# One written table orders the items of a step, in place of an order worked out by a greedy rule

### What does this kernel compute?

```python
# attention, 16 heads of 8 channels, batch by batch
q, k, v = split(x @ w_attn + b_attn)
att = where(causal, q @ k.T / sqrt(8), -inf)
z   = sort(att)                              # sparsemax over each row of keys
tau = (cumsum(z)[k - 1] - 1) / k             # k: size of the support
att = maximum(att - tau, 0)
x   = layernorm(x + (att @ v) @ w_proj + b_proj)
# mixture of experts: 8 routed (top 2 of softmax scores + bias) and one shared
y_e = (silu(x @ w1[e]) * (x @ w3[e])) @ w2[e]
out = layernorm(x + shared(x) + sum of gate_e * y_e over the two chosen)
```

### What does the change do?

The class with the estimated times and the loops of the greedy rule are removed. Three texts take their place: one for the start, one for a step and one for the end. The text for a step names kinds of items, with how many times each comes, and it is read seven times; a kind whose batch does not exist in a step is skipped. Every batch still has the same items with the same instructions. The text for the end keeps the items of the last batches in a written order. TensorE gets one more wait: the first "transposed" item of a batch now waits until ScalarE has read all "up" results of the experts before it, since it can now stand ahead of their last "down". The diff, cut to its core (most of the removed lines and the middle of the text for the end are left out):

```diff
-class Order:
...
+AHEAD = dict(scores=1, sort=1, up=-2, down=-2, copy_out=-2, turn_out=-2, sum_out=-2, scale_out=-2,
+                    residual=-1, scale_x1=-1, turn_x1=-1, logits=-1, route=-1, softmax=-1, turn_gates=-1,
+                    project_x=2, project_qk=2, project_v=2, second_parts=2, load_stacks=2)
+
+
+HEAD = """
+    project_x:0 project_qk:0*2 project_v:0 second_parts:0 load_stacks:0 scores:0*3 project_x:1
+    scores:0*2 project_qk:1 scores:0*2 project_qk:1 scores:0*2 project_v:1 scores:0*3 second_parts:1
+    scores:0*52 sort:0 load_stacks:1
+"""
+STEP = """
+    up*3 down*2 up*2 down*2 up down up*2 down up down up count_short down residual up flags down up
+    scores fix down up down scores up scores turn_tau scores down scores up scores down scores*2 up
+    scores*2 down up scores*3 down scores up scores down scores*2 transposed down scores pad_v scores*2
+    down scale_x1 scores copy_out transposed scores transposed turn_out sum_out transposed turn_x1
+    scores transposed scores*2 transposed mask logits transposed*2 route scores*2 transposed mask route
+    scores transposed softmax times_v scores*2 route transposed route transposed route times_v
+    transposed scores transposed mask route scores transposed scale_out scores project_x scores*2 route
+    scores times_v mask transposed load_residual scores*2 transposed project_qk scores transposed
+    route*2 transposed scores times_v scores route mask transposed scores*2 transposed route scores
+    route mask route project_qk scores*2 transposed times_v transposed scores*2 transposed mask scores
+    route bias_residual times_v transposed*2 scores*3 transposed route project_v transposed scores
+    transposed route scores*4 mask times_v transposed mask route*2 scores*2 second_parts transposed
+    scores transposed times_v route scores transposed scores*2 transposed*2 scores times_v mask
+    transposed*2 sort transposed*2 mask turn_gates transposed times_v mask times_v*2 copy_y load_stacks
+    project_y
+"""
+END = """
+    up:5*3 down:5 up:5 down:5 up:5 down:5 up:5 down:5 up:5 down:5 up:5 down:5 residual:6 count_short:7
+    flags:7 up:5 down:5 fix:7 turn_tau:7 scale_x1:6 up:5 down:5 up:5 down:5 up:5 down:5 turn_x1:6 up:5
+    down:5 up:5 down:5 pad_v:7 load_residual:7 bias_residual:7 transposed:7 logits:6 route:6
...
+"""
+STEPS = (STEP, STEP, STEP, STEP, STEP, STEP, STEP)
 
 
 def schedule():
 
 
...
+    blocks = [(g, block) for g in range(4) for block in range(3)]
+    tiles = [(g,) + tile for g in range(4) for tile in tiles_of_transposed(g)]
+    args = dict(scores=[(r,) for r in range(ROWSETS)], up=[(j,) for j in range(TILES)],
+                down=[(j,) for j in range(TILES)], route=[(step,) for step in range(ROUTE)],
+                project_qk=[(0,), (1,)], mask=blocks, times_v=blocks,
+                transposed=[(n,) + tile for n, tile in enumerate(tiles)])
+    items, taken = [], {}
+
+    def take(word, s):
+        kind, _, times = word.partition("*")
+        kind, _, batch = kind.partition(":")
+        n = int(batch) if batch else s + AHEAD.get(kind, 0)
+        for _ in range(int(times or 1)):
+            if 0 <= n < B:
+                k = taken[kind, n] = taken.get((kind, n), -1) + 1
+                items.append((kind, BATCHES[n]) + args.get(kind, [()])[k])
+
+    for word in HEAD.split():
+        take(word, None)
+    for s, step in enumerate(STEPS):
+        for word in step.split():
+            take(word, s)
+    for word in END.split():
+        take(word, None)
+    return items
 
 
 def program(nc, x, w_attn, b_attn, w_proj, b_proj, router_w, expert_bias, w1, w2, w3, sw1, sw2, sw3, out):
@@ -829,6 +642,8 @@
                 p = b.p
                 if n == 0:
                     pe.wait_ge(tau_rows, 48 * b.n + 48)
+                if n == 0 and b.n > 1:
+                    pe.wait_ge(up_act, 2 * TILES * min(b.n - 1, TAIL))
                 if n == 1 and b.n > 1:
                     pe.wait_ge(o_copied, min(b.n - 1, TAIL))
 
```

More of the change, by code:

```diff
@@ L29 @@
 TAIL = B - 3
[L30 to L37, removed]
 NORM = 2
@@ L140, in schedule @@
-def schedule():
[L143 to L306, removed]
-    for _ in chosen:
-        pass
-    for _ in expert:
-        pass
-    add("copy_out", f)
-    add("turn_out", f)
-    expert = experts(b)
-    next(expert)
-    next(expert)
-    add("sum_out", f)
-    next(expert)
-    next(expert)
-    add("scale_out", f)
-    for _ in expert:
-        pass
-    add("copy_out", b)
-    add("turn_out", b)
-    add("sum_out", b)
-    add("scale_out", b)
-    return order.items
@@ new lines @@
+"""
[3 more added lines that the diff above has]
+    down:5 up:5 down:5 pad_v:7 load_residual:7 bias_residual:7 transposed:7 logits:6 route:6
+    transposed:7 route:6 softmax:6 route:6*2 up:5 down:5 transposed:7 route:6*4 transposed:7 mask:7
+    route:6*4 transposed:7 route:6*4 up:5 down:5 transposed:7 route:6*3 turn_gates:6 transposed:7*2
+    times_v:7 mask:7 up:5 down:5 transposed:7*2 mask:7 transposed:7 up:5 down:5 transposed:7 times_v:7
+    transposed:7*2 times_v:7 mask:7 down:5 transposed:7*3 down:5 copy_out:5 transposed:7 times_v:7
+    mask:7 transposed:7*2 mask:7 transposed:7 up:6 transposed:7 times_v:7 transposed:7*2 times_v:7
+    mask:7 transposed:7*3 up:6 transposed:7 times_v:7 mask:7 transposed:7*2 mask:7 transposed:7 up:6
+    down:6 transposed:7 times_v:7 transposed:7*2 times_v:7 mask:7 up:6 down:6 transposed:7*3 up:6 down:6
+    transposed:7 times_v:7 mask:7 transposed:7*2 mask:7 times_v:7*2 copy_y:7 project_y:7 up:6 down:6
+    residual:7 up:6 down:6 up:6 down:6 scale_x1:7 turn_out:5 sum_out:5 up:6 down:6 up:6 down:6 up:6
+    down:6 turn_x1:7 scale_out:5 up:6 down:6 logits:7 up:6 down:6 route:7*2 softmax:7 route:7*5 up:6
+    down:6 route:7*6 up:6 down:6 route:7*6 up:6 down:6 turn_gates:7 up:6 down:6 up:6 down:6*3 copy_out:6
+    turn_out:6 up:7*2 sum_out:6 up:7 down:7 up:7 down:7 scale_out:6 up:7 down:7 up:7 down:7 up:7 down:7
+    up:7 down:7 up:7 down:7 up:7 down:7 up:7 down:7 up:7 down:7 up:7 down:7 up:7 down:7 up:7 down:7 up:7
+    down:7 up:7 down:7 up:7 down:7*3 copy_out:7 turn_out:7 sum_out:7 scale_out:7
```

### What does the profiler show before the change?

How to read it: one execution, slowest core, us unless ns; L and a number is a source line. 1 busy time by engine, 2 the same in 40 slices (tenths; PEclk the granted TensorE clock), 3 DMA queues, 4 the chain that set the end, 5 groups by cost and what they waited for, 6 DMA issues and landing times. The chain is left out here.

```text
span 838.6 us, 12781 instructions
## 1 busy us (share of the span) xinstructions
PE 616.7 (74%) x3780; PEld 358.3 (43%) x3781; DVE 622.4 (74%) x2537; ACT 372.4 (44%) x817; POOL 404.0 (48%) x555
## 2 busy tenths in 40 slices
PE   3473089539876897689778977888658984798785
PEld 1231034215444543464356435644436342545574
DVE  7299777995896689978996889688956989302422
ACT  2100036314742475347534763376315751675543
POOL 4110023321458544984478446844765338734433
PEclk9955559755989899999989998999988998889988
DMA  6230000120041002300230023002300020020030
GB/s 176 83 108 0 0 16 14 54 75 14 15 170 31 17 26 107 108 16 27 102 113 17 26 103 113 16 14 92 124 1 16 15 102 0 16 102 1 13 113 13
DMA packets 41627, 45.51 MB, mean 54 GB/s; under 512 B 4561, under 2 KB 39505, under 8 KB 39505
## 3 DMA queue, kind: packets, MB, share of 16 engines
q1 hardware_dynamic: 41552, 44.65, 16.0%
HBM read 23.14 MB, written 2.23 MB: 30 GB/s over the span
## 5 line engine op out<-in xcount | busy, mean ns | idle before, releaser
L1066 DVE MAX8 top<-s_ps 128x8 f32<-128x64 f32 (+4 forms) x1920 | 312.2, 235 | 79.5 <-PE s_ps L795 77.7
L981 ACT ACTIVATE p_t<-t_ps 128x512 f32<-128x512 f32 x307 | 174.1, 597 | 82.3 <-PE t_ps L844 78.3
L793 PE MATMUL s_ps<-k_st,q_st 72*128 72x128 bf16 (+3 forms) x512 | 153.5, 341 | 32.9 <-DMA k_st<-parts 16.0
L704 POOL TENSOR_SCALAR_AFFINE_SELECT p_t<-p_t 128x512 f32<-128x512 f32 x128 | 97.8, 779 | 144.2 <-ACT p_t L981 143.8
L747 POOL TENSOR_TENSOR hid<-hid,gate 128x256 f32<-128x256 f32 x128 | 109.8, 859 | 46.3 <-DVE hid L1248 38.7
L844 PE MATMUL t_ps<-q_st,k_st 75*128 75x512 bf16 (+2 forms) x491 | 117.5, 315 | 10.8 <-ACT p_t L981 8.3
L733 POOL TENSOR_TENSOR hid<-silu,lin 128x256 f32<-128x256 f32 x108 | 100.5, 931 | 48.9 <-ACT lin L1010 48.4
L795 PE MATMUL s_ps<-mask_q,ident 128*128 128x128 bf16 x512 | 114.7, 242 | 0.0
L857 PE MATMUL y_ps<-p_t,v_pad 128*32 128x512 f32 (+3 forms) x1024 | 95.7, 473 | 19.1 <-POOL p_t L704 18.9
L793 PEld LDWEIGHTS s_ps<-k_st,q_st 72*128 72x128 bf16 x512 | 53.1, 104 | 122.6 <-DVE top L1066 83.1
L914 PE MATMUL t_ps<-hid,wd 128*128 128x256 f32 x180 | 59.9, 415 | 31.5 <-POOL hid L747 30.8
(11 more groups left out here) (147 smaller groups left out, 1047.8 us busy)
## 6 DMA issues: line engine op xcount, KB each, us to landing
gate<-gates_t SPq DMA_DIRECT2D x16, 1024.0 KB, 5.8
q_st<-parts SPq DMA_DIRECT2D x72, 128.0 KB
k_st<-parts SPq DMA_DIRECT2D x72, 128.0 KB
x_in<-in_L_attn_x SPq DMA_DIRECT2D x8, 256.0 KB, 2.7
x_res<-in_L_attn_x SPq DMA_DIRECT2D x8, 256.0 KB, 3.0
out<-f_summed SPq DMA_DIRECT2D x8, 256.0 KB, 2.2
wu<-in_L_ffn_w SPq DMA_DIRECT2D x1, 512.0 KB, 6.0
wv<-in_L_ffn_w SPq DMA_DIRECT2D x1, 512.0 KB, 6.8
```

Source lines behind the costliest of these rows:

```text
L704: last = nc.gpsimd.affine_select(out=on_diagonal, in_=on_diagonal, compare_op=ALU.is_ge, fill=0.0, base=0, pattern=[[0, 4], [1, P]], chann ...
L793: nc.tensor.matmul(bank[:, 0:w], q_st[p][0:KROWS, h * T + qt * P:h * T + qt * P + P], k_st[p][0:KROWS, h * T:h * T + w], start=True, stop= ...
L981: nc.scalar.activation(dst, src, ACT.Relu).then_inc(p_ready, 1)
L1066: last = nc.vector.max(top[:, r, k, :], s_ps[(b.n * ROWSETS + r) % SBANKS][:, k:w:count])
```

### How fast was the old version?

| | |
|---|---|
| time, median of 3 runs | 838.66 us (838.04 to 838.76) |
| the profiled execution's own time | 840.6 us |
| its span | 838.6 us |
| PE busy | 616.7 us, 74% |
| DVE busy | 622.4 us, 74% |
| ACT busy | 372.4 us, 44% |
| POOL busy | 404.0 us, 48% |
| scores on DVE (MAX8, 1920 instructions) | 312.2 us |
| DMA, 16 queues' share in q1 | 16.0% |

### What happened to the run time?

Run time went down by 3.6%.

The kernel takes 807.68 us (median of 4 runs, 807.25 to 810.04) against 838.71 us before (4 runs). The ratio is 0.9636, with a 95% interval of 0.9616 to 0.9656: 31.0 us less. The profiled execution has a span of 805.3 us, before 838.6 us.

The account below looks back on a forecast made before the run. VectorE was taken to set the pace, its busy time a floor. About 4 us for each of four full steps gave 16 us; 838.7 - 16 + 1.5 is 824 us, 8 times in 10 between 808 and 839.

Parts of the forecast that it names:

- VectorE sets the pace: Full step, sort to sort: VectorE busy 78.2 of 91.0 us, TensorE 73.9; VectorE's busy time stays as a floor.
- the remaining waits for scores may only change places, and I count nothing for them: VectorE's other waits for score tiles in a full step: no gain counted.
- The term of the front: Sum of an earlier short-row count and work ahead of turn_tau: about 4 us for a full step.
- The two places in it: TensorE's late short-row count (3 us taken back) and its standing for the threshold (1 to 1.5 us).
- The wait ahead of the flags: After the sort, VectorE idles 4.0 us for TensorE's short-row count; an earlier count takes back 3 us.
- The other place: TensorE stands 1.53 us for the threshold; scores and expert items between fix and turn_tau give back 1 to 1.5 us.
- The 4.0 us: VectorE's one wait ahead of the flags, part of its 12.8 us idle; 3 us of it taken back.
- four full steps: Steps counted for the gain: about 4 us each, about 16 us in all.
- 1.5 us for the first two steps: First steps have no experts to move; an order not fitted to them may cost 1 or 2 us.
- The end is as before: The kernel's end: no change expected.
- the added wait on ScalarE: The wait the change adds on ScalarE should be met when it is reached.
- The way to the other side: Gates turned after the sort: experts late, GpSimd stalls, VectorE starves early, about 845 us; slower by over 0.2% had 0.16.

### Why was the prediction wrong: the right sign from the wrong half of the step?

I forecast 824 us, with 808 to 839 as the range: 14.7 us less. Measured were 807.68 us, 31.0 us less. The size was off by more than a factor of two. That the direction was right was luck, since the half of the step from which I took it makes the kernel slower when it is changed alone.

In what follows a step runs from one sort's start to the next (numbered 0 to 6), its front is what stands ahead of its first transposed item (the sort stage is the part of it in which the sort runs), and its attention stage is the rest. Lengths of stages are those of step 4 where no other is named.

**The main cause of the gain is the order of the attention items.** With the old order in front and the new order from the first transposed item on, the kernel took 823.7 us (two runs at 815.1 and 818.8, two at 828.5 and 828.6) against 839.7 us on the same chip. In the profile of the run at 815.1 us the seven steps lost 23.0 of the 30.5 us that they lose under the whole change. The attention stage of a full step fell from 38.1 to 34.0 us at the full clock, and VectorE's waits for score tiles in it from 4.6 to 0.8 us. With the new order in front alone the kernel took 848.7 us, 9.0 us more than before. The prediction had this half in one clause, "the remaining waits for scores may only change places, and I count nothing for them". That is the term that failed.

**"VectorE sets the pace" was read from the mean of a whole step, and from too long a stretch.** The rows gave VectorE as busy 78.2 of 91.0 us and TensorE 73.9, but that stretch runs 4 us into the next sort. From one sort's start to the next it is 73.9 and 71.7 of 86.7 us, so VectorE leads by 2.2 us and not by 4.3. In the attention stage alone TensorE was busy 34.1 of 38.1 us and VectorE 33.3. There both are nearly full, and a wait of TensorE reaches the stage: with its 0.9 us wait for the gates taken away, the stage was 0.8 us shorter. TensorE's 3.8 us of waits in that stage were there to read: 1.4 us for ScalarE's relu tiles, 1.2 us for score banks, 0.9 us for the gates, 0.3 us for the experts' output copy. The new order leaves 1.1 us of them, and TensorE also does 1.4 us less work there, part of it because one times_v item now stands behind the last scores item, in the shadow of the sort. Of the 4.1 us, three pieces were tried one on top of the other: turning the gates behind the sort took 0.8 us off the stage, the times_v item 0.7 us, an earlier scale_out 0.3 us. The other 2.3 us were not separated. Putting one score item ahead of each times_v, the simplest story of an empty queue, took off 0.6 us at the full clock, and made the kernel slower (847.4 us).

**The term of the front, 4 us a full step, was mis-sized.** Over the whole step it measured as nothing: with the new attention order, steps 3 to 5 took 81.6 to 82.6 us under the old front and 82.1 to 82.5 us under the new one. Part of that is the clock. In steps 3 and 4 of the new kernel the attention stage took 36.9 us at a granted clock of 0.95, in steps 2 and 5 35.4 us at 1.00. An estimate for the new order with the clock full throughout is the front of step 4, 45.2 us, and that 35.4, which is 80.6 us; with the old front and a full clock it was 81.6. That is 1.0 us and not 4.

The two places in it, one by one. The wait ahead of the flags, of which I took back 3 us, did go (4.0 to 0 us). But in the same step VectorE then waited 2.4 us for score tiles and for the threshold between the sort's end and the turning of tau, in place of 0.3, and the sort stage grew from 27.3 to 28.6 us. So from the sort's start to the turning of tau the step took 36.5 us before and 36.2 after, with more items ahead of that turning in the list. The other place, TensorE standing for the threshold, I had at 1 to 1.5 us. Turning tau directly behind fix again brings that wait back, and costs 1.3 us between the sort's end and the first transposed item. Yet the full steps came to 81.9 us and the kernel to 810.4 us, because in that kernel the attention stage kept the full clock in steps 3 and 4 and gave 1.5 us back. Whether the place of turn_tau has to do with that was not tried.

**The 4.0 us were also read from a step with a slowed clock.** The kernel before runs the same list in steps 3 and 4. TensorE waited as long in both, and then ran the first expert matmuls at different speeds. First step 3, then step 4:

```profile
331.09 1.07 PE L857 MATMUL y_ps<-p_t,v_pad 128*32 128x384 f32 x16 [2.43 <-POOL p_t L704]
...
335.00 0.60 PE L905 MATMUL work<-x_t,wu 128*128 128x256 f32 x2
...
416.77 1.07 PE L857 MATMUL y_ps<-p_t,v_pad 128*32 128x384 f32 x16 [2.44 <-POOL p_t L704]
...
421.76 1.06 PE L905 MATMUL work<-x_t,wu 128*128 128x256 f32 x2
```

The granted clock of these rows is 1.00 and 0.50: a pair that takes 0.60 us at 2.4 GHz takes 1.06 us at 1.2 GHz. The granted clock of the sort stage was 1.00 in step 3 and 0.88 in step 4, the count came 3.4 or 5.7 us after the sort, and the flags' wait was 1.8 or 4.0 us. By the Trainium skill, page "TensorE: Matmul & The Clock Gate", section "What's actually happening", the engine has just these two speeds and takes the slower one after it has stood idle; the rows agree on the two speeds, and on a fall behind waits, though the same waits did not always bring it. In the new order the wait for the masks at that place is 1.3 us instead of 2.4, and the sort stage kept the full clock in four of the five steps with experts, in the kernel before in one of five.

The 2.2 us between the two waits were not worth 2.2 us either. Step 4 was only 1.0 us longer than step 3 (86.7 and 85.7 us), because its sort took 27.3 us and not 28.6. Three instructions of the sort on VectorE were 0.4 us shorter each in step 4. One of them, first in step 3 and then in step 4:

```profile
338.91 1.10 DVE L1083 TENSOR_TENSOR m_b<-m_a 128x512 f32<-128x512 f32 x1
...
424.19 0.69 DVE L1083 TENSOR_TENSOR m_b<-m_a 128x512 f32<-128x512 f32 x1
```

In step 3 GpSimd's first expert instruction had begun at 336.80 us, ahead of this one; in step 4 it began at 424.44 us, behind it. Experts that come earlier make the count come earlier, and in these rows the sort longer.

**Smaller terms.** I counted four full steps; a fifth, the last, has experts ahead of the count as well. I added 1.5 us for the first two steps, which have no experts; they became 7.4 us shorter, and 7.0 us with the new attention order alone. Not all of that is order: in the kernel that only turned the gates later, step 0 has exactly the old list and took 76.9 us against 78.6, with a granted clock of 0.86 in its attention stage against 0.82. In step 1 the attention stage fell from 43.2 to 39.3 us at nearly the same clock (0.80 and 0.81). "The end is as before" held (157.0 against 156.7 us), and the added wait on ScalarE cost nothing: TensorE was not idle ahead of the first transposed item in any step. The way to the other side, gates that come too late once they are turned behind the sort, did not happen: that move alone brought 7.1 us.

**What stays open.** The two halves do not add: the new attention order alone gave 16.0 us (22.8 with the two runs near 817), the new front alone cost 9.0, and together they gave 31.0. Once the attention order is new, the new front is worth 7.6 us in the profiles, and 8.2 of them lie in steps 2 and 6, in which flagged rows are repaired (91.5 and 96.0 us fall to 88.0 and 91.3), with 0.6 lost in the other five. The place of turn_tau accounts for 2.0 us of these two steps. What gives the rest was not found. That the new front is slower under the old attention order goes with a lower clock in its profile (0.83 to 0.84 in the sort stages of steps 4 to 6, and 0.84 in the attention stage of step 6, which took 42.8 us against 37.9), but no run kept the clock and changed only the order.

### What carries over to other kernels?

Before a change of order is priced, take a step from one mark to the next of the same kind, cut that into stages, and ask in each one how full each engine is. An engine that comes second over the whole step can be the first in the stage where the gain lies, and there its own waits, not those of the engine that is fuller on average, are what a better order removes. A wait that ends at one place is worth its time only if what follows does not take it back, so read it in two steps with the same list, and look at the granted clock of both before using its length in a sum.

### What did the runs show of the hardware?

- TensorE's granted clock can fall in one step and not in the next with the same list of items and nearly the same waits. With one score ahead of each times_v, the attention stage took 37.5 us at 1.00 (waits of 3.8 us) and 40.2 us at 0.92 (3.6 us) in the same execution; the difference is larger than what any single edit gained in that stage.
- An instruction of the sort on VectorE (128x512, f32) took 0.69 us where no GpSimd instruction ran when it began, and 1.10 or 1.21 us where one was running. In the kernel before, the 24 instructions of the sort kept VectorE busy 26.9 us in step 4 and 28.2 us in step 3, where GpSimd began with the experts earlier.
- Orders differ in how much they spread from run to run: 841.8 to 853.4 us with one score ahead of each times_v and 831.0 to 837.0 us with the gates moved (10 runs each, the same chip), 807.9 to 811.3 us for the table with tau turned early (4 runs, another chip). Whether the clock makes that difference was not tried.
- An edit can shorten one stage by 0.7 us in every step (37.3 to 36.6 us) and leave the sum of the steps where it was (599.0 and 598.6 us), when the stages ahead of it take longer (3.5 us over seven steps; in step 3 at 0.86 and 0.88 of the clock against 0.94 and 1.00).
